# Two attention layers: the keys' convolution as two strips in one bank, and frames that run into one another

## What was changed

In layer 0, both halves of the keys' convolution go to one bank, `mc_ps`, as two matmuls of 64 weight columns, one for the upper and one for the lower 64 partitions. The queries' first half goes to `mb_ps`, the second to `mc_ps`. The values' convolution starts at the end of the row before. VectorE's evacuations move by one tile.

In layer 1, `k_hi`, `k_lo`, `v_t` and `v_unscale` get two sides, one for even and one for odd frames; `k_next` and its copy go. `end(b)` goes: the last chunk's remaining values, division and output convolution run inside the next frame's first chunk, as between any two chunks. The next frame's low keys are made in four quarters and its values are taken in the last two chunks of a frame. In the last frame nothing is prepared for a next one.

```diff
-            def conv_th(h, t, bank):
-                pe.matmul(bank[:, 0:HALF], w_th[:, :], x_rows[:, t % XR, h * HF:(h + 1) * HF, :],
-                          start=True, stop=True).then_inc(th_done, 1)
+            def conv_th(t):
+                for h in range(2):
+                    mm = pe.matmul(mc_ps[h * CI:(h + 1) * CI, 0:HALF], w_th[:, h * CI:(h + 1) * CI],
+                                   x_rows[:, t % XR, h * HF:(h + 1) * HF, :], start=True, stop=True,
+                                   skip_group_check=True)
+                mm.then_inc(th_done, 1)
...
+            def start_g(r):
+
+                pe.wait_ge(b_ready, r * 2 + 1)
+                pe.wait_ge(q_ready, r * 2 + 1)
+                pe.wait_ge(x_loaded[(r + LEAD) % XR], times(r + LEAD, XR))
+                conv_g(r + LEAD)
...
-                if more and ct == 0:
+                if more and ct == 1:
                     pe.wait_ge(b_ready, r * 2 + 2)
                     pe.wait_ge(q_ready, r * 2 + 2)
-                    pe.wait_ge(x_loaded[(r + LEAD) % XR], times(r + LEAD, XR))
-                    conv_g(r + LEAD)
-                if more and ct == 1:
-                    conv_th(0, r + LEAD, mc_ps)
-                if more and ct == 2:
-                    pe.wait_ge(g_summed, r + (LEAD + 1))
-                    conv_th(1, r + LEAD, mb_ps)
+                    conv_th(r + LEAD)
                 if ahead and ct == 3:
                     if more:
-                        pe.wait_ge(th_ready, r * 2 + (2 * LEAD + 1))
...
-                    conv_ph(0, r + 1, mc_ps)
+                        pe.wait_ge(g_summed, r + (LEAD + 1))
...
+                    conv_ph(0, r + 1, mb_ps)
                 if ahead and ct == 4:
...
-                    conv_ph(1, r + 1, mb_ps)
+                    conv_ph(1, r + 1, mc_ps)
+                if r + 1 + LEAD < HEIGHT and ct == 5:
+                    start_g(r + 1)
...
-                    if ct in (1, 4) and r > 0:
-                        take_z(ct // 4, r - 1)
-                    if ct in (1, 2) and more:
-                        take_th(ct - 1, r + LEAD, (mc_ps, mb_ps)[ct - 1])
+                    if ct in (1, 5) and r > 0:
+                        take_z(ct // 5, r - 1)
+                    if ct in (2, 3) and more:
+                        take_th(ct - 2, r + LEAD)
...
-    V_SLOTS = (14, 15, 16, 17)
+    V_SLOTS = (14, 15)
...
-        k_next = sb("k_next", [P, KEYS], F32R)
-        k_hi = sb("k_hi", [P, KEYS], F32R)
-        k_lo = sb("k_lo", [P, KEYS], BF16)
-        v_t = sb("v_t", [P, KT, VW], F16)
+        k_hi = sb("k_hi", [P, 2, KEYS], F32R)
+        k_lo = sb("k_lo", [P, 2, KEYS], BF16)
+        v_t = sb("v_t", [P, 2, KT, VW], F16)
...
-                    if not at_edge(i) and kt in KV_SLOTS:
-                        if u == 0:
+                    if more and not at_edge(i) and kt in KV_SLOTS:
+                        if i == UNROLL:
                             pe.wait_ge(x_loaded, (b + 2) * (16 * XLOADS))
...
                     if kt < LAG:
-                        if not first:
+                        if g > 0:
                             values(KT - LAG + kt, g - 1)
...
-            def end(b):
-                g = (b + 1) * CHUNKS - 1
-                for kt in range(KT - LAG, KT):
-                    values(kt, g)
-                turn_y(g, [(maxrow_low, g + 2)])
-                conv_out(g)
...
+                    if more and i == CHUNKS - 1 and kt == 16:
+                        take_unscale(b + 1)
+                        take_v(range(2), b + 1)
+                    if more and i == CHUNKS - 1 and kt == 17:
+                        take_v(range(2, 3), b + 1)
...
+                        low_keys(0, b + 1)
+                    if more and i == CHUNKS - 1 and kt in (10, 12, 14):
+                        low_keys(kt // 2 - 4, b + 1)
+                    if more and i == CHUNKS - 1 and kt == 17:
+                        low_v(b + 1)
```

More of the change, by code:

```diff
@@ L652, in _ @@
                 cut_rest(t)
-            for h, bank in enumerate((mc_ps, mb_ps)):
+            for h, bank in enumerate((mb_ps, mc_ps)):
                 take_b(h, 0, bank)
@@ L710, in _, with take_th @@
             dve.wait_ge(w_ready, 8)
-            def take_th(h, t, bank):
-                dve.wait_ge(th_done, t * 2 + h + 1)
+            def take_th(h, t):
+                half = slice(h * CI, (h + 1) * CI)
+                dve.wait_ge(th_done, t + 1)
                 dve.tensor_scalar(th[0:CI, t % TH, 3:3 + WIDTH, h * HF:(h + 1) * HF],
-                                  bank[0:CI, 0:HALF].rearrange("p (f c) -> p c f", f=HF), B_TH[0:CI], None,
+                                  mc_ps[half, 0:HALF].rearrange("p (f c) -> p c f", f=HF), B_TH[half], None,
                                   ALU.add).then_inc(th_ready, 1)
@@ L741, in _ @@
                 take_g(t)
-                take_th(0, t, mc_ps)
-                take_th(1, t, ma_ps)
+                for h in range(2):
+                    take_th(h, t)
                 take_g_low(t)
-            for h, bank in enumerate((mc_ps, mb_ps)):
+            for h, bank in enumerate((mb_ps, mc_ps)):
                 take_q(h, 0, bank)
@@ L808, in _ @@
                     if ct in (3, 4) and ahead:
[L809 removed]
+                        take_q(ct - 3, r + 1, (mb_ps, mc_ps)[ct - 3])
                     if ct == 2 and not more and ahead:
@@ L1018, in uses_before, with chunk_loop @@
         def uses_before(b, i):
-            conv = min(max(i - UNROLL, 0), CHUNKS - 2 * UNROLL) * len(KV_SLOTS)
+            conv = min(max(i - UNROLL, 0), CHUNKS - 2 * UNROLL) * len(KV_SLOTS) if b + 1 < frames else 0
             return b * FRAME_USES + START_USES + i * PARTS + conv
-        def chunk_loop(eng, chunk):
-            chunk.start()
+        LAST = frames * CHUNKS - 1
+        def chunk_loop(chunk):
             for b in range(frames):
                 for i in range(CHUNKS):
-                    chunk(b, b * CHUNKS + i, i, i % UNROLL, i == 0, i if i >= CHUNKS - UNROLL else False)
-                chunk.end(b)
+                    chunk(b, i, b * CHUNKS + i, i % UNROLL, b + 1 < frames)
         block = ctx.enter_context(nc.Block())
@@ L1082, in _, with chunk @@
                 pool.sem_inc(stored[u], 16)
-            def chunk(b, g, i, u, first, last):
+            def chunk(b, i, g, u, more):
                 for kt in range(KT):
@@ L1088, in chunk @@
                                        ALU.subtract).then_inc(low_done, 1)
-            chunk.start, chunk.end = lambda: None, lambda b: None
-            chunk_loop(pool, chunk)
+            chunk_loop(chunk)
         @block.tensor
@@ L1108, in conv_q, with max_scores @@
                 mm.then_inc(q_done, 1)
-            def max_scores(u, pair, use, keys):
+            def max_scores(u, pair, use, side):
                 pe.wait_ge(mx_reduced, use + (2 - MX))
@@ L1117, in max_scores @@
                     mm = pe.matmul(mx_ps[:, use % MX + n, 0:width], q_hl[half, u, q:q + P],
-                                   keys[half, key:key + width], start=True, stop=True)
+                                   k_hi[half, side, key:key + width], start=True, stop=True)
                 mm.then_inc(mx_done, 2)
@@ L1161, in values, with turn_y @@
                 mm.then_inc(pv_done, 1)
-            def turn_y(g, more=()):
-                wait_apart(pe, (zeroed, 7), [(y_ready, g + 1), *more])
+            def turn_y(g):
+                pe.wait_ge(y_ready, g + 1)
                 for q in range(0, QT, 2):
@@ L1173, in conv_out, with chunk @@
                 pe.matmul(m_ps[:, :], w_out_lo[:, :], y_hl[:, :], start=False, stop=True).then_inc(z_done, 1)
-            def chunk(b, g, i, u, first, last):
-                i_st = None if isinstance(last, bool) else i
+            def chunk(b, i, g, u, more):
+                side = b % 2
                 uses = uses_before(b, i)
                 used = 0
+                new_frame = i == CHUNKS - 1
                 for kt in range(KT):
@@ L1181, in chunk @@
                         pe.wait_ge(maxrow_low, g + 1)
[L1182 to L1185, removed]
+                        if i == 0:
+                            pe.wait_ge(khi_ready, (b + 1) * 4)
+                            pe.wait_ge(klo_ready, (b + 1) * 4)
+                    if g > 0 or kt >= 2:
                         pe.wait_ge(exp_done, g * KT + (kt - 1))
-                    scores(u, kt)
@@ L1188, in chunk @@
[L1188 to L1196, removed]
-                    if not at_edge(i) and kt in KV_SLOTS:
-                        if u == 0:
+                    scores(u, kt, side)
@@ new lines, in chunk @@
+                    if g < LAST:
+                        if kt == 0:
+                            pe.wait_ge(q_low, g + 2)
+                            if i == 0:
+                                pe.wait_ge(v_ready, b + 1)
+                            if new_frame:
+                                pe.wait_ge(khi_ready, (b + 2) * 4)
```

(194 more changed lines are left out.)

90 lines of the change are left out of this document (45 added, 45 removed).

## The computation

```python
# layer 0 (F_ = 8 frames, I = 64, T = 17 neighbours)
g = neighborhoods(conv1x1(x, g_w, g_b))          # values
th = neighborhoods(conv1x1(x, theta_w, theta_b)) # keys
ph = conv1x1(x, phi_w, phi_b)                    # queries
f = jnp.einsum('pfc,pck->pfk', ph, th)
y = jnp.einsum('pfk,pkc->pfc', jax.nn.softmax(f, axis=-1), g)
...
x = W_y + W_y_r + x
# layer 1 (CI = 64, 96 x 96 queries, 48 x 48 keys a frame)
g_x = maxpool2(conv1x1(x, g_w, g_b)).reshape(b, CI, -1).transpose(0, 2, 1)
theta_x = conv1x1(x, theta_w, theta_b).reshape(b, CI, -1).transpose(0, 2, 1)
phi_x = maxpool2(conv1x1(x, phi_w, phi_b)).reshape(b, CI, -1)
f = jnp.einsum('bqc,bck->bqk', theta_x, phi_x)
y = jnp.einsum('bqk,bkc->bqc', jax.nn.softmax(f, axis=-1), g_x)
...
return W_y + x
```

## Baseline

| | before |
|---|---|
| time, median of 3 (lowest to highest) | 5275.99 us (5274.86 to 5276.8) |
| profiled execution: its time, its span | 5270.9 us, 5269.1 us |
| TensorE matmuls (PE) busy | 4983.8 us, 95% |
| VectorE (DVE) | 4064.6 us, 77% |
| ScalarE (ACT) | 3322.8 us, 63% |
| GpSimd (POOL) | 3530.9 us, 67% |
| granted TensorE clock, mean | 0.984 |

### Profiler output for the unedited kernel

One profiled execution on the slowest core, in us unless ns is written; L12 is line 12 of the kernel. 1 busy time (PEld: TensorE's weight loads), 2 busy tenths in 40 slices (PEclk: granted clock), 3 DMA queues, 4 the chain that ended last, 5 costly groups with the idle time before them and its releaser, 6 DMA issues.

```text
span 5269.1 us, 194227 instructions
## 1 busy us (share of the span) xinstructions
PE 4983.8 (95%) x81858; PEld 3350.9 (64%) x81858; DVE 4064.6 (77%) x8187; ACT 3322.8 (63%) x6660; POOL 3530.9 (67%) x3850
## 2 busy tenths in 40 slices
PE   4999999999999977999999999999999999999999
PEld 3777777777777754665665665665665665665665
DVE  2888888888888876777777777777777777777777
ACT  0666666676666654666666666666666666666666
POOL 0444444444444444888888888888888888888887
PEclk9999999999999998999999999999999999999999
DMA  6766666666666631001001001001001001000000
GB/s 128 139 132 133 132 129 130 127 133 132 128 133 132 133 67 70 14 14 50 14 14 48 14 14 50 14 14 50 14 14 48 14 14 50 14 14 14 12 14 16
DMA packets 620415, 331.94 MB, mean 63 GB/s; under 512 B 583995, under 2 KB 585449, under 8 KB 615273
## 3 DMA queue, kind: packets, MB, share of 16 engines
q1 hardware_dynamic: 619561, 319.60, 27.0%
HBM read 211.25 MB, written 108.28 MB: 61 GB/s over the span
## 4 chain that ended last, share of the span: by engine, by line
PE 52%; DVE 5%; issue 4%; ACT 1%; POOL 1%; DMA 0%; SPq 0%; POOLq 0%; DVEq 0%; ACTq 0%
PE o_ps L1158 17%; PE st_ps L1146 10%; PE st_ps L1144 10%; PE mx_ps L1117 7%; DVE part_max L1411 4%; PE mx_ps L1125 3%; PE m_ps L1105 2%; PE m_ps L1140 1%; PE m_ps L1172 1%; PE m_ps L1166 1%; PE m_ps L1173 1%; POOL probs_low L1087 1%; DVE v_f L1451 0%; DMA x_sb<-layer_out 0%; DVE q_mx L1422 0%
## 5 line engine op out<-in xcount | busy, mean ns | idle before, releaser
L1087 POOL TENSOR_TENSOR probs_low<-probs 128x512 f16<-128x512 f32 x2592 | 2667.5, 1052 | 642.3 <-ACT probs L1305 628.2
L1305 ACT ACTIVATE probs<-st_ps 128x512 f32<-128x512 f32 x2592 | 1500.3, 596 | 984.1 <-PE st_ps L1146 972.3
L1411 DVE TENSOR_REDUCE part_max<-mx_ps 128x2 f32<-128x1024 f32 (+1 forms) x1450 | 1553.7, 1114 | 295.6 <-PE mx_ps L1117 283.5
L1158 PEld LDWEIGHTS o_ps<-v_t,probs 128*128 128x128 bf16 x20736 | 1102.0, 98 | 676.6 <-issue 449.9
L1146 PE MATMUL st_ps<-q_hl,k_hi 128*128 128x512 f32 x2592 | 1498.8, 585 | 0.0
L1158 PE MATMUL o_ps<-v_t,probs 128*128 128x65 f16 (+1 forms) x20736 | 1376.1, 195 | 16.2 <-POOL probs_low L1087 16.1
L1158 PE MATMUL o_ps<-v_t,probs_low 128*128 128x65 f16 x10368 | 1045.8, 192 | 0.0
L1144 PE MATMUL st_ps<-q_mx,k_lo 128*128 128x512 bf16 x2592 | 991.5, 383 | 7.0 <-DVE q_mx L1422 5.1
L836 POOL TENSOR_TENSOR probs_low<-probs 128x336 f16<-128x336 f32 x576 | 431.2, 749 | 793.7 <-ACT probs L668 793.7
L1158 PEld LDWEIGHTS o_ps<-v_t,probs_low 128*128 128x128 f16 x10368 | 815.2, 99 | 0.0
L668 ACT ACTIVATE probs<-neg_s,lifted 128x336 f32<-128x336 f32 x576 | 332.4, 577 | 540.2 <-DVE lifted L757 529.6
(11 more groups left out here) (164 smaller groups left out, 7950.2 us busy)
## 6 DMA issues: line engine op xcount, KB each, us to landing
g_far<-layer_g SPq DMA_DIRECT2D x96, 720.0 KB, 6.0
g_near<-layer_g SPq DMA_DIRECT2D x96, 432.0 KB, 4.8
x_rows<-in_x_dram SPq DMA_DIRECT2D x96, 384.0 KB, 5.8
layer_out<-z_row SPq DMA_DIRECT2D x96, 384.0 KB, 6.7
x_sb<-layer_out SPq DMA_DIRECT2D x32, 1152.0 KB, 9.2
out_dram<-res SPq DMA_DIRECT2D x144, 256.0 KB, 2.0
layer_g<-g_parts SPq DMA_DIRECT2D x96, 288.0 KB, 3.1
gr_win<-rgb_fields_padded SPq DMA_DIRECT2D x480, 33.5 KB
```

Of the source, the lines that this page charges most:

```text
L1087: pool.tensor_tensor(probs_low[:, kt % RING_P, :], probs[:, kt % RING_P, :], prob_high(kt), ALU.subtract).then_inc(low_done, 1)
L1158: mm = pe.matmul(out, part[:, q * P:(q + 1) * P], v, start=(kt == 0 and q == 0 and n == 0), stop=(kt == KT - 1 and n == 2), skip_group_che ...
L1305: act.activation(probs[:, kt % RING_P, :], st_ps[:, kt % 2, :], ACT.Exp).then_inc(exp_done, 1)
L1411: dve.tensor_reduce(part_max[:, :].rearrange("p (half q s) -> p half q s", half=2, s=SUBS)[:, :, tile, sub], mx_ps[:, use % MX:use % MX + ...
```

## Expected

The prediction took TensorE to set the pace in both layers where the change acts. Its terms, 73 + 15 + 42 + 25 - 10 = 145 us saved, gave 5131 us, between 5080 and 5185.

## Timing with the edit

Faster: a run takes 1.5% less time than it did.

The changed kernel takes 5195.62 us (median of 4, 5194.37 to 5201.16) beside 5276.4 us for the kernel before (median of 4, one run more than in the table above): ratio 0.9848, 95% interval 0.9831 to 0.9865. That is 81 us faster, where 145 us were forecast; the time lies above the range of 5080 to 5185 us.

A forecast was written before the change was run, and what follows sets the result against it.

The forecast's parts named there:

- That TensorE sets the pace of layer 0 by its work: Layer 0, 600 to 1000 us: TensorE, busy 380.93 of 400 us, sets the pace; 15 us of its idle time could go.
- The halved convolution: Layer 0, keys' convolution: as two 64-column strips a row falls from 1.66 to about 0.9 us, saving 73 us.
- That the values' convolution in the row before gives VectorE slack: Layer 0: VectorE waits 1.2 us a row for this convolution; moving it earlier gives the slack a faster row needs.
- The boundaries of frames: Layer 1: interleaving last and first chunks removes idle time and slow clock, 7 boundaries x 6 = 42 us.
- The last frame: Layer 1: no next frame is prepared, saving 19 us of convolution and perhaps 6 for the last chunk's maxima and transposes.
- The 10 us for larger memsets and new waits: Memsets at the start and waits for the next frame's values in layer 1 may give back 10 us.
- The strongest way to the other side: Layer 0's chain through VectorE and ScalarE holds the row, lengthened 1 us: about 5300 us; slower was given 0.04.

## Review

### Why the prediction was wrong in size and right in direction

The kernel became 81 us faster (5276.4 to 5195.62 us, ratio 0.9848). The main part, about 50 us by the traces and 45 us when layer 1 alone was changed, comes from layer 1: frames that run into one another and a last frame that prepares nothing. Layer 0 gives about 29 us by the traces (35 us by the runs), where 88 were counted, and there the forecast failed.

**That TensorE sets the pace of layer 0 by its work: half wrong, the step that failed.** The forecast read 95% busy, took 73 us for the halved convolution and 15 us more for idle time that would go. A row's total of busy time was the wrong view, since each tile also has a length below which the next one waits. The copy of the transposed probabilities to SBUF, for a tile two places back, stands in ScalarE's program behind the exponential of the newest scores, and VectorE's copy of the low parts behind their mask. With that at least about 3.18 us pass from the scores of a tile to the values of the next, and a tile shorter than about 2.58 us makes the next one wait. Work in a tile that is longer counts in the row; work taken from a tile that ends up shorter returns as a wait. Tile 2 went from 2.66 to 1.96 us and the next one from 2.94 to 3.56: 0.70 us won, 0.62 lost. Putting the removed full-width matmul back into tile 2 of 92 rows, its result unused, cost 1 us of a full price of 64 (ratio 0.985 for 0.9848, each known within 0.002); the same matmul in tile 5 made the row 0.70 us longer by the medians and the kernel 31 us slower. So waits per row rose from 0.76 to 1.00 us (0.62, 0.28, 0.08 and 0.02 in four tiles; 0.24 x 92 = 22 us more), where 15 us less was counted.

**The halved convolution: right mechanism, size too large.** Forecast: 1.66 us a row would become 0.9 (the pair of 0.66 us on which this rests would give 0.98 by its positions). From start to start, the first full-width half took 0.74 us, and the second made its tile 0.70 us longer (2.66 us for 1.96 without it). The pair of strips takes 0.80 us, and 0.09 us more pass ahead of it: the output convolution of layer 0 takes 0.70 us to the start of a full-width job and 0.79 to that of the strips. This is 0.55 us won instead of 0.76. The sums of busy time (159.6 to 85.6 us) promised 74 us because each group's time holds its records' tails, which overlap with the next instruction. Per row, without waits, TensorE's work fell from 17.79 to 17.26 us (18.55 - 0.76 and 18.26 - 1.00), 0.53 us. Of the gap of 59 us in layer 0, the missing 0.23 us of work a row makes about 21 us and the 0.40 us by which the waits missed their forecast (0.24 more for 0.16 less) about 37. The Trainium skill's page "TensorEngine Tiling (Array Packing)", section Theoretical Speedup, allows up to twofold where a dimension is at most 64; this trace has 1.44 / 0.89 = 1.6 with the 0.09. The Trainium skill's same page, section Key Properties, says that a change of tiling mode drains TensorE. The 0.09 us ahead of the strips agree with it; that draining is their cause no run here shows.

**That the values' convolution in the row before gives VectorE slack: right, but the move was worth something for another reason.** VectorE's wait for this convolution fell from 112.5 to 5.5 us. What the row shows is that the convolution fills a tile: moved from tile 0 to tile 5, it removed the wait behind tile 5 (0.76 us) and left tile 0 at 2.29 us with a wait of 0.28 behind it. That is 0.48 us a row won, by the trace alone; no run moved this convolution by itself.

**The boundaries of frames: right.** The forecast counted 6 us of idle time and slow clock at each of seven boundaries, 42 us; measured are 36.7 over frames 0 to 6. The last chunk of a frame and the first of the next took 31.1 + 21.2 us and now take 23.7 + 23.2 (medians).

**The last frame: half the size.** The forecast took 25 us, mainly the whole busy time of the keys' and values' convolutions that the last frame no longer makes; measured are 13.2. A chunk without the two convolutions takes 21.4 us for 22.1, and not 1.6 us less. Timelines of after show one chunk of an earlier frame with them (TensorE) and one of the last frame without (TensorE and VectorE):

```profile
4615.02 0.81 PE L1128 MATMUL mx_ps<-x_sb,w_kv 128*128 128x384 f32 x2
4616.03 0.38 PE L1147 MATMUL st_ps<-q_mx,k_lo 128*128 128x512 bf16 x1
4616.87 0.60 PE L1143 MATMUL m_ps<-ident,neg_max 128*1 128x128 f32 x4
4617.31 0.38 PE L1147 MATMUL st_ps<-q_mx,k_lo 128*128 128x512 bf16 x1
```

```profile
5010.83 0.39 PE L1147 MATMUL st_ps<-q_mx,k_lo 128*128 128x512 bf16 x1
...
5011.57 0.49 DVE L1398 TENSOR_SCALAR q_mx<-m_ps,cols 64x256 bf16<-64x256 f32 x1
...
5012.16 0.60 PE L1143 MATMUL m_ps<-ident,neg_max 128*1 128x128 f32 x4 [0.32 <-issue]
5012.60 0.38 PE L1147 MATMUL st_ps<-q_mx,k_lo 128*128 128x512 bf16 x1
```

The first convolution costs 0.56 us in its step (1.46 to 0.90 us, medians over 9 chunks). Without it the transposes of the maxima (L1143) start 1.33 us behind the scores and no longer 0.84: 0.49 us are given back at the next wait. The program has the transposes wait there for VectorE's copy of the queries (L1398), which reads the bank that they write: it ends at 5012.06, and their weights are loaded from 5012.13, 0.07 us later, as in the other eight chunks. So this too is work taken out ahead of a wait, by the trace and the program alone; no run tested it.

**The 10 us for larger memsets and new waits: too much.** The start grew by 1.9 us and the stretch before layer 1's first scores by 0.7, and the cost of the first chunk of a frame (23.2 us for 21.2) is already in the 36.7.

**The strongest way to the other side** (layer 0's chain through VectorE and ScalarE sets the row) named the true limit, but as all or nothing. It does not hold the whole row, which became 0.29 us shorter by the medians of its tiles and not 1 us longer: it sets a floor under each tile, and only the tiles under it lose.

### What to carry to other kernels

Where an in-order pipeline hands tiles between engines, find the shortest tile that its chain allows, and lay side jobs so that each tile is just above it; time taken out of a tile at the floor was not gained here (0.70 us out, 0.62 back in the next tile). A busy share of 95% does not show this: compare the start-to-start times of the tiles, with and without a side job, and see whether the tile behind a short one waits. Put work back into the place it was taken from as a test: if it is free there, that place was not the limit.

### What was not expected of the hardware

Going from wide matmuls to 32- or 64-column strips cost about 0.10 us at three places: low transposes to a full-width matmul take 0.22 us from start to start (1005.94 to 1006.16 in the trace of before), to the scores in strips 0.32 (1018.14 to 1018.46); the transposes of y to a full-width convolution 0.33 us, to strips 0.43; the output convolution to a full-width one 0.70 us, to strips 0.79. It is not one price for all: from a full-width convolution to the scores in strips it is 0.74 us for 0.70 in most tiles, 0.04 more. A reader who prices a strip by its busy time misses this.

The stops that the profile puts down to "issue" go with loads of instructions: in the changed kernel all 30 of over 0.3 us between 200 and 1800 us, 34 us together, end 1.27 to 1.80 us behind the end of such a load.
